# The expert stage of a graph network: root and norm behind the next tile's first low part, weights split ahead of the store, first weights loaded after their last use

**Trace summary.** One profiled execution on the slowest core, in us unless ns is written; L12 is line 12 of the kernel. 1 busy time (PEld: TensorE's weight loads), 2 busy tenths in 40 slices (PEclk: granted clock), 3 DMA queues, 4 the chain that ended last, 5 costly groups with the idle time before them and its releaser, 6 DMA issues. The chain is left out here.

```text
span 1252.0 us, 18117 instructions
## 1 busy us (share of the span) xinstructions
PE 1014.2 (81%) x5496; PEld 793.9 (63%) x5497; DVE 619.6 (49%) x1441; ACT 480.4 (38%) x895; POOL 216.6 (17%) x270
## 2 busy tenths in 40 slices
PE   1887983989998989987069988979997998935698
PEld 0333551878887878876058766867785886733464
DVE  8784845565565556554565453333233333226335
ACT  3975501653445453552023233323233322213443
POOL 3000000123222222223500012102302310221000
PEclk9898986899999989998579998999998999977999
DMA  3002035586568787582531244335433542343031
GB/s 114 1 2 102 34 120 211 168 338 204 204 193 291 253 273 271 193 293 92 142 110 35 78 158 136 78 124 135 101 93 126 119 93 84 68 134 139 29 117 58
DMA packets 73702, 172.59 MB, mean 138 GB/s; under 512 B 6816, under 2 KB 7216, under 8 KB 73136
## 3 DMA queue, kind: packets, MB, share of 16 engines
q1 hardware_dynamic: 59744, 134.13, 31.3%
q0 software_dynamic: 10304, 31.22, 9.8%
q10 hardware_dynamic: 3600, 6.56, 1.4%
HBM read 139.61 MB, written 32.28 MB: 137 GB/s over the span
## 5 line engine op out<-in xcount | busy, mean ns | idle before, releaser
L978 PE MATMUL ps_h<-rowsT,w_sb 128*128 128x128 f32 x1536 | 189.1, 288 | 19.6 <-DMA w_sb<-in_L_ffn_w 18.6
L978 PEld LDWEIGHTS ps_h<-rowsT,w_sb 128*128 128x128 f32 x1536 | 187.9, 204 | 23.8 <-issue 22.1
L102 PE MATMUL ps_y<-w_hl,hT_hl 128*128 128x512 f32 x576 | 140.6, 400 | 11.3 <-DVE hT_hl L1060 11.0
L102 PEld LDWEIGHTS ps_y<-w_hl,hT_hl 128*128 128x128 f32 x576 | 106.4, 188 | 39.4 <-DVE hT_hl L1060 15.5
L102 PE MATMUL ps_f<-w_hl,meanT 128*128 128x512 f32 x384 | 95.7, 400 | 2.5 <-DVEq L1664 2.5
L102 PE MATMUL ps_f<-w_hl,xnT 128*128 128x512 f32 x384 | 92.3, 389 | 0.0
L1021 ACT ACTIVATE hT<-ps_h,b1T 128x128 f32<-128x128 f32 x192 | 54.7, 368 | 90.9 <-PE ps_h L978 90.8
L1060 DVE TENSOR_TENSOR hT_hl<-hT,hT_hl 128x512 fp32r<-128x512 f32 x48 | 44.1, 920 | 89.1 <-ACT hT_hl L1026 84.9
L102 PEld LDWEIGHTS ps_f<-w_hl,meanT 128*128 128x128 f32 x384 | 74.0, 194 | 18.4 <-issue 2.7
L1045 DVE TENSOR_TENSOR w_hl<-w_sb,w_hl 128x1024 fp32r<-128x1024 f32 x64 | 74.1, 1220 | 21.5 <-ACT w_hl L1006 21.5
L102 PEld LDWEIGHTS ps_f<-w_hl,xnT 128*128 128x128 f32 x384 | 72.1, 188 | 15.0
(11 more groups left out here) (362 smaller groups left out, 1619.4 us busy)
## 6 DMA issues: line engine op xcount, KB each, us to landing
w_sb<-in_L_ffn_w SPq DMA_DIRECT2D x32, 2048.0 KB, 9.5
h_dram<-h SPq DMA_DIRECT2D x32, 257.0 KB, 3.1
x<-in_L_gnn_Wl SPq DMA_DIRECT2D x8, 1024.0 KB, 5.8
x<-in_L_gnn_Wr SPq DMA_DIRECT2D x8, 1024.0 KB, 5.5
f_sb<-in_L_ffn_f SPq DMA_DIRECT2D x2, 4096.0 KB, 15.2
y_dram<-y_out ACTq DMA_DIRECT2D x25, 256.0 KB, 5.0
count_dram<-count_rows SPq DMA_DIRECT2D x8, 512.0 KB, 2.6
affine<-in_L_ffn_b SPq DMA_DIRECT2D x16, 256.0 KB, 9.4
```

Of the source, the lines that this page charges most:

```text
L102: ins = pe.matmul(ps, left(a, i), right(b, i), start=start and u == 0, stop=stop and u == len(terms) - 1, **kw)
L978: ins = pe.matmul(ps_h[:, f, :], w1_sb[:, b, c, f * P:(f + 1) * P], rowsT[:, c, :], start=c == 0, stop=c == DC - 1)
```

**Starting point.**

- time, median of 3: 1253.9 us
- the profiled execution: time, span: 1253.65 us, 1252.0 us
- mean granted TensorE clock: 0.915
- busy over the span: PE, DVE, ACT, POOL: 1014.2, 619.6, 480.4, 216.6 us
- first product of a tile (64 matmuls), undisturbed: 7.31 us
- second product of a tile (24 matmuls): 5.86 us
- low part of half an activation on VectorE (line 1060), mean: 0.92 us
- table loads of ScalarE at line 1021: 13, of 1.28 us each
- gather of a tile's rows, issue to landing: least, median, most: 3.3, 6.2, 8.1 us
- a weight load of 2 MB, issue to landing, median: 9.5 us

**Reference program.**

```python
scores = xf @ gate_w + gate_b                       # xf: (1024, 512), layer-normed
topk_s, topk_i = jax.lax.top_k(scores, 2)
comb = (one_hot(topk_i, 16) * softmax(topk_s, axis=1)[..., None]).sum(1)
for eid in range(16):
    h = gelu(xf @ w1[eid] + b1[eid], approximate=False)      # (1024, 1024)
    y = h @ w2[eid] + b2[eid]                                # (1024, 512)
    mu, var = mean and variance of y over the last axis
    y = (y - mu) / sqrt(var + 1e-05) * gamma[eid] + beta[eid]
    out = out + comb[:, eid:eid + 1] * y
```

**Modification.** SyncE issues the load of w1 when the last first product of the expert has ended, and the affine vectors apart from it, when GpSimd has finished. VectorE does the root and norm of the last tile between the first and the second low part of the present one, with cleared buffers for the first tile and one more root and norm after the loop; GpSimd's counts move by one or two accordingly. ScalarE splits w2 ahead of the store, and runs one Gelu on a single column ahead of the loop.

```diff
         def load_w1(sp, e, b):
             sp.dma_start(w1_sb[:, b, :, :], ...).then_inc(w1_in[b], 16)
+
+        def load_affine(sp, e, b):
             for i, v in enumerate((b2, gamma, beta)):
                 sp.dma_start(affine[:, b, i, :], ...).then_inc(affine_in[b], 16)
...
                             sp.wait_ge(w2_ready, (e + 2) * W2Q)
                             load_w2(sp, e + 2)

+                            sp.wait_ge(h_done, (before + tiles) * 2)
+                            load_w1(sp, e + 2, b)
                             sp.wait_ge(y_ready, before + tiles + 1)
-                            load_w1(sp, e + 2, b)
+                            load_affine(sp, e + 2, b)
...
                         pool.wait_ge(affine_in[b], (pair + 1) * 48)
-                        pool.wait_ge(y_normed, g + 1)
+                        pool.wait_ge(y_normed, g + 2)
                         pool.wait_ge(y_stored, (g + 1) * 16)
                         pool.tensor_tensor(y_out[:, :], y_norm[:, :], affine[:, b, 1, :], ALU.mult
                                            ).then_inc(y_scaled, 1)
-                        pool.wait_ge(y_scaled, g + 1)
+                        pool.wait_ge(y_scaled, g + 3)
...
                     act.nop().then_inc(h_taken, 2)
+                    act.activation(hT[:, 0, 0:1], st.ones[:, 0:1], ACT.Gelu)
                     take_rows(0)
...
                                 take_rows(g + 1)
-                                store(g)
                                 with act.If(act.value_load(first[0:1, bass.ds(g, 1)], min_val=0, max_val=1)):
                                     split_w2(e + 2, 1 - b)
+                                store(g)
...
+                    def take_low(g, i):
+                        dve.wait_ge(h_high, g * 2 + (i + 1))
+                        half = slice(i * 4, i * 4 + 4)
+                        dve.tensor_tensor(hT_hl[:, 1, half, :], hT[:, half, :], hT_hl[:, 0, half, :].bitcast(F32),
+                                          ALU.subtract).then_inc(hT_ready, 1)
+
+                    def root_of_last(step):
+                        rsqrt_steps(dve, step, rs[:, 0:1], mean[:, 1:2], LN_EPS, rs[:, 1:2], rs[:, 2:3])
+
+                    def norm_last(g):
+                        dve.wait_ge(y_scaled, g + 1)
+                        dve.tensor_scalar(y_norm[:, :], y[:, :], mean[:, 0:1], rs[:, 0:1],
+                                          ALU.subtract, ALU.mult).then_inc(y_normed, 1)
...
                                 g = (before + j).with_bounds(min_val=0, max_val=MAXT - 1)
-                                for i in range(2):
-                                    dve.wait_ge(h_high, g * 2 + (i + 1))
-                                    half = slice(i * 4, i * 4 + 4)
-                                    dve.tensor_tensor(hT_hl[:, 1, half, :], hT[:, half, :],
-                                                      hT_hl[:, 0, half, :].bitcast(F32), ALU.subtract
-                                                      ).then_inc(hT_ready, 1)
+                                step = LoopChain(dve, own, g * STEPS)
+                                take_low(g, 0)
+                                root_of_last(step)
+                                norm_last(g)
+                                take_low(g, 1)
                                 with dve.If(dve.value_load(first[0:1, bass.ds(g, 1)], min_val=0, max_val=1)):
                                     split_w2(e + 2, 1 - b)
-                                step = LoopChain(dve, own, g * STEPS)
                                 dve.wait_ge(affine_in[b], (pair + 1) * 48)
+                                dve.wait_ge(y_normed, g + 1)
                                 dve.wait_ge(y_done, g + 2)
...
                                 step(dve.bn_aggr(mean[:, :], stat[:, :]))
-                                rsqrt_steps(dve, step, rs[:, 0:1], mean[:, 1:2], LN_EPS, rs[:, 1:2], rs[:, 2:3])
-                                dve.wait_ge(y_ready, g + 1)
-                                dve.tensor_scalar(y_norm[:, :], y[:, :], mean[:, 0:1], rs[:, 0:1],
-                                                  ALU.subtract, ALU.mult).then_inc(y_normed, 1)
-                                dve.wait_ge(y_normed, g + 1)
                                 assert step.n == STEPS
+                    _, n, last = expert(dve, EX // 2 - 1, 1)
+                    root_of_last(LoopChain(dve, own, (last + n) * STEPS))
+                    norm_last(last + n)
```

More of the change, by code:

```diff
@@ L704, in _ @@
                     load_w1(sp, 0, 0)
+                    load_affine(sp, 0, 0)
                     load_w2(sp, 0)
@@ L708, in _ @@
                     load_w1(sp, 1, 1)
+                    load_affine(sp, 1, 1)
                     sp.wait_ge(xn_stored, 16)
@@ L1050, in _ @@
                     dve.nop().then_inc(y_done, 1)
+                    dve.nop().then_inc(y_scaled, 2)
+                    def take_low(g, i):
[9 more added lines that the diff above has]
+                                          ALU.subtract, ALU.mult).then_inc(y_normed, 1)
+                    first_step = kit.dve_chain.on(dve)
+                    dve.memset(mean[:, :], 0.0)
+                    dve.memset(rs[:, :], 0.0)
+                    first_step(dve.memset(y[:, :], 0.0))
                     with dve.Fori(0, EX // 2) as pair:
```

**Estimate beforehand.** TensorE was taken to set the pace of the expert stage, so only its waits could be won: 16 + 8 + 8 - 4 = 28 us, shaded to 26, giving 1228 us; range 1219 to 1239.

**After the run.** New time over old: 1.027, so slower.

The changed kernel took 1289.76 us (1287.52 to 1291.02) against 1254.5 us: ratio 1.027, 95% interval 1.0239 to 1.0301. The prediction was 1228 us, in a range of 1219 to 1239 us. The profiled execution has a span of 1285.9 us and a mean granted clock of 0.902.

A forecast was written before the change was run, and what follows sets the result against it.

The forecast's parts named there:

- the charge for the later gather: Expert stage: 4 us given back for the row gather starting later and for low halves that come slightly late.
- Start of the gather: GpSimd's row gather, behind a norm ending about 1.8 us later, starts at about 13.4 us of a 13.8 us tile, not 11.6.
- the tile that the prediction read: Tile before the change: root and norm from 359.90 to 362.68, gather at 11.6 us of a 13.8 us tile.
- Landing time: Gathered rows have some 7.6 us to land, where 6.2 is the median and 8.1 the most.
- The clock: TensorE passes after first-weight waits take 8.98 us against 7.31, some 1.7 to 2.9 us each; 8 us won.
- the way to end slower: Later gather makes TensorE wait 2 us in each of 24 tiles, 48 less 28 won: about 1274 us; chance 0.03.
- Low parts: TensorE's thirteen waits for the activation's low half: 8 of 11.0 us won by moving root and norm and dropping table loads.
- First weights: TensorE's five waits for first weights: loading them sooner wins 16 of 18.6 us, plus 8 us of slow passes.
- Sum of the two parts: Gains added: 16 + 8 us for first weights and 8 us for low halves, before 4 us given back.

**Why the prediction was wrong.**

**The main cause.** In GpSimd's order the gather of the next rows stands behind the scaling of a tile, and the change delayed the norm that releases the scaling. In ten tiles the gather therefore started only 2.4 to 4.5 us into the next tile's first product, just when the end of the split of the second weights (w2) into high and low parts sent off the next load of 2 MB, and it landed in 6.4 to 8.6 us. TensorE waited 45.6 us for these rows, and 16.0 us of second products and 4.7 us of transposes came on top, run at a lowered clock. It took both, the late start and the load beside it. With the gather alone put ahead of the scaling, and everything else of the change kept, the waits vanished and the kernel took 1240.49 us in place of 1289.76 (ratios to the kernel before 0.9916 and 1.027), though eleven of the gathers still took 6.1 to 8.2 us. With ScalarE's store alone put back ahead of the split, so that the split and the load behind it came later, the gathers still started 1.0 to 3.8 us into the first product in most tiles, but landed in 3.5 to 6.7 us; the waits fell to 4.8 us and the kernel took 1255.82 us.

**The step that failed: the charge for the later gather.** The prediction saw that a later norm means a later gather, and charged 4 us for it and for late low parts; it measured 66 us. Its sizes were wrong.

- Start of the gather. It was put at 13.4 us after the start of the tile's first product; in the ten tiles it was 15.7 to 20.1, in one of them 17.6 (342.22 - 324.67). The norm ended 9.2 us into that tile, in the kernel before 6.9 us in the tile that the prediction read and 4.7 in the one behind it: later by 2.2 to 4.5 us, not by 1.8. GpSimd's two passes then took 4.0 us (334.05 to 338.06) instead of 2.6, beside VectorE's low part and split, and from their end to the gather went 4.2 us. The latter could have been read before: at the end of an expert the kernel before already spends up to 2.1 us idle ahead of the index copy and 3.3 us in all from shift to gather; the tile that the prediction read was one without it. In the kernel before, one tile further:

```profile
376.56 1.27 POOL L938 TENSOR_TENSOR y_out<-y_out,affine 128x512 f32<-128x512 f32 x1
379.91 0.50 POOL L927 COPY index<-rowlist 128x1 uint32 x1 [2.08 <-issue]
381.18 1.00 POOL L919 DMA_INDIRECT rows<-xn_dram,index  x1 [0.77 <-POOL index L927]
```

- Landing time. The prediction took 6.2 us, and 8.1 as the most. In nine of the ten waits it was 7.5 to 8.6 us, since the split's end sends off the next 2 MB of second weights within 0.7 us of the gather, and the early first weights (w1) go out near it too. With the split put back behind the store, five gathers that started 3.8 us into the first product, with the weights 2.8 us behind them, landed in 3.5 to 4.7 us. The median of 6.2 us mixed two cases that the kernel before already shows apart: gathers that followed a load of 2 MB by 2.2 to 3.3 us landed in 6.2 to 7.7 us, those with no load in the 8 us ahead of them in 3.3 to 4.5.
- The clock. The prediction counted passes slowed by a lower clock only for the waits that go away. A wait of about 5 us left the second product behind it at 7.87 us instead of 5.84, at a mean grant of 0.71.
- The end of the stage. The sum had no term for the root and norm that now follow the loop: in the four kernels with the norm moved the next layer's first matmul waited 50.0 to 50.5 us, in the two without 48.6.

The prediction named this outcome as the way to end slower, at 1274 us, but with 2 us in each of 24 tiles and a chance of 0.03; it was 4.6 us on average in ten tiles, and the slow passes on top.

**What slowed the passes and the gather.** In the changed kernel VectorE's split took 6.02 us instead of 4.63 beside GpSimd's shift, and GpSimd's two passes, beside VectorE's low part and split, 1.75 and 2.17 us instead of 1.27 each. The Trainium skill's page "SBUF — State Buffer", section "Who interferes with whom", says that a VectorE instruction with two SBUF inputs contends with a GpSimd instruction that reads SBUF. The trace agrees with it: the low part and the split both have two inputs in SBUF. The Trainium skill's page "DMA: Bandwidth & Descriptors", section "Queues, rings and completion order", says that each DMA engine takes turns between the queues that have work, a packet at a time. Landing times of 3.4 us alone and 8.2 us among weight loads agree with a gather that shares the engines.

**The steps that came true, and how far.**

- Low parts (TensorE's waits for the low half of the activation): 8 us were expected from moving root and norm, and the waits fell by 10.8 us, from 11.0 to 0.2. Part of that is luck, as a TensorE that waits for rows gives VectorE time: with the gather put ahead of the scaling the waits for low parts were 4.2 us, 6.8 won. ScalarE's table loads were counted into this, and no gain from them shows: with 13 of them down to one and the norm left in its old place, the waits were still 12.8 us.
- First weights (w1): 16 us of waits and 8 us of slow passes were expected from loading them earlier; 12.1 and 8.2 came. Here too the late gathers helped, as they held TensorE up: with the gather put ahead of the scaling the waits for first weights were back at 17.9 us. With all of the change but the norm's move the waits for first weights were 2.1 us and the kernel took 1232.84 us, a ratio of 0.9849.
- Sum of the two parts: they do not add. With the gather repaired and the norm moved, the kernel took 1240.49 us, not less than the 1232.84 us without the move. The waits for low parts were 4.2 us instead of 12.8, but those for first weights 17.9 instead of 2.1. Where experts of a single tile follow each other, both weight loads go out together when the split of w2 ends (at 379.36 and 379.93 us with the norm moved, at 381.00 and 381.57 without), and the first product that needs them starts at 395.95 and 395.23: a TensorE that gets there sooner only waits longer.

**What to carry to other kernels.**

When a step is moved back, follow the engine that it releases through its whole program order, not only through the work on that tile: here a prefetch stood behind the delayed step, and its own dependence had long been met. Put a prefetch where its buffer becomes free, ahead of work that waits for a slower chain. Take the landing time of a small gather from the case in which it meets the large loads that the same change moves, and count the slower pass behind each new wait.

**What the runs showed of the hardware that was not expected.**

- A gather of 128 rows landed in 3.3 to 9.0 us over the six kernels, depending on the 2 MB loads in flight: in 3.5 to 4.7 us in five gathers with no such load in the 14 us ahead of them and the next one 2.8 us behind, in 7.5 to 8.6 us in nine of the changed kernel where one went out within 0.7 us of them and another close to it.
- GpSimd needs 1.3 to 3.0 us between its shift and the index copy at the end of an expert, in which the profile shows no wait ("issue"); at tiles inside an expert it was about 0.5 us. What it does there was not isolated; the new loop bounds that are read at this point are the likely part.
- The granted clock costs more than the wait suggests: ten waits of 45.6 us in all were followed by 20.7 us of slower passes.
